# Two back transforms of a pair on four row groups, and an order of the loop by pairs

**Trace summary.** One profiled execution on the slowest core, in us unless ns is written; L12 is line 12 of the kernel. 1 busy time (PEld: TensorE's weight loads), 2 busy tenths in 40 slices (PEclk: granted clock), 3 DMA queues, 4 the chain that ended last, 5 costly groups with the idle time before them and its releaser, 6 DMA issues.

```text
span 241.1 us, 8750 instructions; the slowest of 8 cores (236.0 to 241.1 us)
## 1 busy us (share of the span) xinstructions
PE 226.9 (94%) x3871; PEld 147.4 (61%) x3871; DVE 151.5 (63%) x377; ACT 118.7 (49%) x235; POOL 100.5 (42%) x100
## 2 busy tenths in 40 slices
PE   8999999999999999999999999999999789999791
PEld 4688856556786465668756556975443464575461
DVE  7076227764644967475378754455985777877784
ACT  2074228771744787455378754635863502812130
POOL 6000082570095065107044630499997232532322
PEclk9999579999999999999999999999999988999997
DMA  6932005270000445100018540000000000000001
GB/s 117 301 94 59 0 1 151 116 217 7 5 3 3 129 134 167 64 5 3 3 35 375 203 135 4 3 3 3 3 3 0 0 3 0 1 3 0 0 3 22
DMA packets 3623, 14.33 MB, mean 59 GB/s; under 512 B 996, under 2 KB 1313, under 8 KB 3458
## 3 DMA queue, kind: packets, MB, share of 16 engines
q1 hardware_dynamic: 3500, 13.68, 18.0%
q10 hardware_dynamic: 86, 0.09, 0.2%
HBM read 13.64 MB, written 0.13 MB: 57 GB/s over the span
## 4 chain that ended last, share of the span: by engine, by line
PE 81%; DVE 9%; ACT 6%; issue 2%; POOL 1%; DVEq 0%
PE banks_d L777 5%; PE banks_b L777 5%; PE banks_c L777 5%; PE banks_a L777 4%; PE banks_d L572 4%; PE banks_b L572 3%; PE banks_b L829 2%; PE banks_b L731 2%; PE banks_d L796 2%; PE banks_c L796 2%; PE banks_a L796 2%; PE banks_b L696 2%; PE banks_d L696 2%; PE banks_c L696 2%; PE banks_a L696 2%; PE banks_a L731 2%
## 5 line engine op out<-in xcount | busy, mean ns | idle before, releaser
L424 POOL TENSOR_TENSOR q_full<-pack_rest,q_w_spread 128x1024 f32<-128x1024 f32 x3 | 5.8, 1926 | 38.6 <-ACT q_w_spread L1078 26.3
L444 POOL CAST gs_h<-mode_products 128x384 f16<-128x384 f32 x18 | 9.0, 502 | 26.2 <-ACT mode_products L1098 26.2
L1046 ACT ACTIVATE s_block_diagonal<-s_spectrum 32x384 f32<-32x384 f32 x24 | 12.5, 522 | 13.5 <-DVE s_spectrum L1168 9.5
L446 POOL TENSOR_TENSOR gs_l<-mode_products,gs_h 128x384 f16<-128x384 f32 x18 | 18.0, 998 | 1.4
L572 PE MATMUL banks_b<-zeros 128*128 128x512 f16 x54 | 14.8, 405 | 0.0
L1115 ACT ACTIVATE s_block_diagonal<-banks_c 64x256 f16<-64x256 f32 x8 | 2.9, 376 | 22.5 <-PE banks_c L917 22.4
L1244 DVE SCALAR_TENSOR_TENSOR r_l<-banks_b,r_h 128x512 f16<-128x512 f32 x16 | 10.3, 686 | 5.3 <-ACT r_h L1088 5.3
L1244 DVE SCALAR_TENSOR_TENSOR r_l<-banks_c,r_h 128x512 f16<-128x512 f32 x16 | 10.3, 686 | 4.2 <-ACT r_h L1088 4.2
L522 POOL TENSOR_TENSOR s_block_diagonal<-s_block_diagonal,minus_half 128x2 f32<-128x2 f32 x8 | 5.6, 694 | 17.5 <-DVE s_block_diagonal L1292 17.4
L1244 DVE SCALAR_TENSOR_TENSOR r_l<-banks_a,r_h 128x512 f16<-128x512 f32 x16 | 10.3, 685 | 3.8 <-ACT r_h L1088 3.8
L1244 DVE SCALAR_TENSOR_TENSOR r_l<-banks_d,r_h 128x512 f16<-128x512 f32 x16 | 10.3, 686 | 3.5 <-ACT r_h L1088 3.4
(11 more groups left out here) (388 smaller groups left out, 722.8 us busy)
## 6 DMA issues: line engine op xcount, KB each, us to landing
mode_weights<-in_w_modes SPq DMA_DIRECT2D x12, 768.0 KB, 5.0
mode_weights<-in_split SPq DMA_DIRECT2D x1, 2024.0 KB, 8.6
head_acc<-in_x_head SPq DMA_DIRECT2D x8, 64.0 KB, 4.1
pack_half<-in_half SPq DMA_DIRECT2D x1, 312.0 KB, 3.6
pack_token<-in_token SPq DMA_DIRECT2D x1, 298.0 KB, 4.7
pack_last<-in_last SPq DMA_DIRECT2D x1, 256.0 KB, 4.9
pack_rest<-in_rest SPq DMA_DIRECT2D x1, 201.0 KB
pack_fwd<-in_fwd SPq DMA_DIRECT2D x1, 160.0 KB, 3.4
```

The source lines that it names most:

```text
L444: P.tensor_copy(y_spectrum(t, 0, n), t.g_full[n % 2]).then_inc(gp_high, 1)
L446: P.tensor_tensor(y_spectrum(t, 1, n), t.g_full[n % 2], y_spectrum(t, 0, n), ALU.subtract).then_inc(gp_low, 1)
L1046: A(placed(t.s_bd[:, g], k), spread(t, g, k), cp).then_inc(bd_act, 1)
```

**Starting point.**

| what | us |
|---|---|
| time, median of 2 runs | 253.1 (252.48 to 253.72) |
| the profiled execution: its time | 242.99 |
| span of its slowest core, core 7 | 241.1 |
| spans of its eight cores | 236.0 to 241.1 |
| TensorE matmuls busy | 226.9 (94%) |
| VectorE busy | 151.5 (63%) |
| ScalarE busy | 118.7 (49%) |
| GpSimd busy | 100.5 (42%) |

**Computes.**

```python
for i in range(4):                                   # L = 4 layers, 32 channels, 64 x 64 images
    x_ft = rfft2(h, norm="ortho")                    # 24 kx (12 low, 12 high) and 12 ky are kept
    out_ft[:, :, :12, :12]  = einsum('bixy,ioxy->boxy', x_ft[:, :, :12, :12], w_lo)
    out_ft[:, :, -12:, :12] = einsum('bixy,ioxy->boxy', x_ft[:, :, -12:, :12], w_hi)
    x1 = irfft2(out_ft, norm="ortho")
    x1 = relu(conv1x1(x1, w1_w[i], w1_b[i]))
    x1 = conv1x1(x1, w2_w[i], w2_b[i])
    h = h + x1
h = conv1x1(relu(conv1x1(h, q1_w, q1_b)), q2_w, q2_b)
h = h + attention0(layernorm(h)); h = h + experts0(layernorm(h))
h = h + attention1(layernorm(h)); h = h + experts1(layernorm(h))
```

**Modification.** In layers 0 to 2 the loop goes by pairs. `u_pair` issues the six steps of the even unit and, three steps behind (`STAGGER`), the six of the odd unit, which uses the other two groups of 32 rows and the other two banks; `u_product` is left for layer 3. The x transform of pair p + 1 stands ahead of the back transforms of pair p instead of behind its first unit. The forward transforms of a pair go one behind the other after the back transforms of the pair that follows. ScalarE and VectorE take their parts in the order that fits this. No product is added or left out.

```diff
@@ -29,6 +29,7 @@
 D, E, TILES = 64, 8, 4
 GT = TILES * 128
 STREAMS = 2
+STAGGER = 3
 ST = TILES // STREAMS
 SC = ST * 128
 
@@ -749,17 +750,44 @@
                                           start=(step == 0), stop=(step == 2))
                     last.then_inc(t_ps, 1)
 
+                def u_step(l, n, step):
+
+                    if step == 0:
+                        pe.wait_ge(t_high, 2 * (l * OG // 2 + n // 2 + 1))
+                        if n == 1 and l == 0:
+
+                            pe.wait_ge(grid_sb, 1)
+                        elif n == 1:
+
+                            pe.wait_ge(q_out, 2 * l)
+                    if step == 4:
+                        pe.wait_ge(t_low, 2 * (l * OG // 2 + n // 2 + 1))
+                    a, b, k = [(a, b, k) for a, b in ((0, "h"), (0, "l"), (1, "h")) for k in range(2)][step]
+                    for i in range(2):
+                        if step == 0 and n >= 2:
+
+                            pe.wait_ge(r_low, 2 * (l * OG + n - 2) + i + 1)
+                        own = slice(32 * (2 * (n % 2) + i), 32 * (2 * (n % 2) + i) + 32)
+                        last = mm(u_banks(l, n)[i], c["inv_y_" + b][own, 128 * k:128 * k + 128], t.t1[a][own, n // 2 % 2, k], start=(step == 0), stop=(step == 5))
+                        if step == 5:
+                            last.then_inc(u_ps, 1)
+
+                def u_pair(l, p):
+
+                    for at in range(6 + STAGGER):
+                        if at < 6:
+                            u_step(l, 2 * p, at)
+                        if at >= STAGGER:
+                            u_step(l, 2 * p + 1, at - STAGGER)
+
                 def u_product(l, n):
 
 
                     pe.wait_ge(t_high, 2 * (l * OG // 2 + n // 2 + 1))
-                    if n == 1 and l == 0:
-
-                        pe.wait_ge(grid_sb, 1)
-                    elif n == 1:
+                    if n == 1:
 
                         pe.wait_ge(q_out, 2 * l)
-                    if l == L - 1 and n == 0:
+                    if n == 0:
                         pe.wait_ge(ld_last, 16)
                     for step, (a, b, k) in enumerate((a, b, k) for a, b in ((0, "h"), (0, "l"), (1, "h")) for k in range(2)):
                         if step == 4:
@@ -768,12 +796,8 @@
                             if step == 0 and n >= 2:
 
                                 pe.wait_ge(r_low, 2 * (l * OG + n - 2) + i + 1)
-                            if l < L - 1:
-                                own = slice(32 * (2 * (n % 2) + i), 32 * (2 * (n % 2) + i) + 32)
-                                w = c["inv_y_" + b][own, 128 * k:128 * k + 128]
-                            else:
-                                own = slice(64 * i, 64 * i + 64)
-                                w = c["inv_q_" + b][own, 128 * (2 * k + n % 2):128 * (2 * k + n % 2) + 128]
+                            own = slice(64 * i, 64 * i + 64)
+                            w = c["inv_q_" + b][own, 128 * (2 * k + n % 2):128 * (2 * k + n % 2) + 128]
                             last = mm(u_banks(l, n)[i], w, t.t1[a][own, n // 2 % 2, k], start=(step == 0), stop=(step == 5))
                             if step == 5:
                                 last.then_inc(u_ps, 1)
@@ -880,17 +904,24 @@
                     if l == 0:
                         head_grid()
                     fill(l, 6, 3)
-                    for n in range(OG):
-                        u_product(l, n)
-                        if n % 2 == 0 and n // 2 + 1 < OG // 2:
-                            t_product(l, n // 2 + 1)
-                        if n >= 1 and l < L - 1:
-                            g_product(l, n - 1)
-                        if n >= 3 and l == L - 1:
-                            q_product_last((n - 3) // 2, (n - 3) % 2)
                     if l < L - 1:
+                        for p in range(OG // 2):
+                            if p + 1 < OG // 2:
+                                t_product(l, p + 1)
+                            u_pair(l, p)
+                            if p > 0:
+                                g_product(l, 2 * p - 2)
+                                g_product(l, 2 * p - 1)
+                        g_product(l, OG - 2)
                         fill(l + 1, 2)
                         g_product(l, OG - 1)
+                    else:
+                        for n in range(OG):
+                            u_product(l, n)
+                            if n % 2 == 0 and n // 2 + 1 < OG // 2:
+                                t_product(l, n // 2 + 1)
+                            if n >= 3:
+                                q_product_last((n - 3) // 2, (n - 3) % 2)
                 for p in (2, 3):
                     for i in range(1 if p == 2 else 0, 2):
                         q_product_last(p, i)
@@ -1081,23 +1112,38 @@
                         act.wait_ge(q_ps, l * OG)
                         for h in range(2):
                             A(t.sums[:, 2 + h] if l == 1 else t.crossed[:, h], q_banks(l - 1)[2 + h], cp).then_inc(q_act, 1)
-                    for n in range(OG + 1):
-                        if n < OG:
-                            for h in range(2):
-                                act.wait_ge(u_ps, 2 * (l * OG + n) + h + 1)
-                                A(t.r[0][:, n, h], u_banks(l, n)[h], ACT.Relu).then_inc(r_high, 1)
-                        if n % 2 == 0 and n // 2 + 1 < OG // 2:
-                            t_high_part(l, n // 2 + 1)
-                        if n >= 1 and l < L - 1:
-                            act.wait_ge(g_ps, l * OG + n)
-                            g = g_banks(l)[(n - 1) % 2][:, 0:BQ * 96].rearrange("p (n o) -> p n o", o=O4)
-                            if n - 1 < GP:
-                                if n >= 3:
-
-                                    act.wait_ge(gp_low, l * GP + n - 2)
-                                A(t.g_full[(n - 1) % 2], g, cp, scale=GS_SCALE / G_SCALE).then_inc(g_full, 1)
-                            else:
-                                A(y_spectrum(t, 0, n - 1), g, cp, scale=GS_SCALE / G_SCALE).then_inc(g_high, 1)
+                    def r_high_part(n):
+                        for h in range(2):
+                            act.wait_ge(u_ps, 2 * (l * OG + n) + h + 1)
+                            A(t.r[0][:, n, h], u_banks(l, n)[h], ACT.Relu).then_inc(r_high, 1)
+
+                    def g_out(n):
+                        act.wait_ge(g_ps, l * OG + n + 1)
+                        g = g_banks(l)[n % 2][:, 0:BQ * 96].rearrange("p (n o) -> p n o", o=O4)
+                        if n < GP:
+                            if n >= 2:
+
+                                act.wait_ge(gp_low, l * GP + n - 1)
+                            A(t.g_full[n % 2], g, cp, scale=GS_SCALE / G_SCALE).then_inc(g_full, 1)
+                        else:
+                            A(y_spectrum(t, 0, n), g, cp, scale=GS_SCALE / G_SCALE).then_inc(g_high, 1)
+
+                    if l < L - 1:
+                        for p in range(OG // 2):
+                            if p + 1 < OG // 2:
+                                t_high_part(l, p + 1)
+                            r_high_part(2 * p)
+                            r_high_part(2 * p + 1)
+                            if p > 0:
+                                g_out(2 * p - 2)
+                                g_out(2 * p - 1)
+                        g_out(OG - 2)
+                        g_out(OG - 1)
+                    else:
+                        for n in range(OG):
+                            r_high_part(n)
+                            if n % 2 == 0 and n // 2 + 1 < OG // 2:
+                                t_high_part(l, n // 2 + 1)
                 for s in range(STREAMS):
                     for h in range(2):
                         act.wait_ge(head_sum, 2 * s + h + 1)
@@ -1237,17 +1283,26 @@
                     if l > 0:
                         head_sum_out(0)
                         head_sum_out(1)
-                    for n in range(OG + 1):
-                        if n < OG:
-                            for h in range(2):
-                                dve.wait_ge(r_high, 2 * (l * OG + n) + h + 1)
-                                V.scalar_tensor_tensor(t.r[1][:, n, h], u_banks(l, n)[h], 0.0, t.r[0][:, n, h], ALU.max, ALU.subtract).then_inc(r_low, 1)
-                        if n % 2 == 0 and n // 2 + 1 < OG // 2:
-                            t_low_part(l, n // 2 + 1)
-                        if n - 1 >= GP and l < L - 1:
-                            dve.wait_ge(g_high, l * (OG - GP) + n - GP)
-                            V.scalar_tensor_tensor(y_spectrum(t, 1, n - 1), g_banks(l)[(n - 1) % 2][:, 0:BQ * 96].rearrange("p (n o) -> p n o", o=O4), GS_SCALE / G_SCALE,
-                                                   y_spectrum(t, 0, n - 1), ALU.mult, ALU.subtract).then_inc(g_low, 1)
+                    def r_low_part(n):
+                        for h in range(2):
```

(18 more changed lines are left out.)

**Predicted.** TensorE bounds the loop before; afterwards ScalarE needs about 4.2 to 4.3 us a pair, TensorE about 4.2. Overlap savings less later start and longer tail leave 0.5 us a layer, 1.5 in all: 251.5 us, range 247.0 to 255.0.

**Effect.** Faster: a run takes 3.6% less time than it did.

The changed kernel took 245.06 us (median of 11 runs, 241.97 to 249.4), the kernel before 253.67 us (median of 10, 251.0 to 255.89). The ratio is 0.9635, 95% interval 0.9506 to 0.9765: 3.65% less time. Medians are over all timed runs; ratios leave out those in which one die was disturbed.

What follows compares the result with a forecast made beforehand.

Steps and rivals of the forecast that it cites:

- no change as the likeliest: Whole kernel: time within 2% of before, chance 0.78; faster by over 2% 0.17, slower by over 2% 0.05.
- 1.5 us in all: Layers 0 to 2: each layer's last copy comes about 0.5 us earlier, 1.5 us together.
- a later start: Start of each layer: x transform of pair 1 waits ahead of the first back transform; unit 0 ends about 1.4 us later.
- a longer tail: End of each layer: two forward transforms and their copies stand behind the last pair, adding about 1.5 us.
- 0.5 us a layer net: Layers 0 to 2: last unit's back transform about 2 us earlier, the layer's last copy about 0.5 us earlier.
- the turns that were forecast: Inverse-y loop: next pair needs both low parts of the first, 1.30 us each, behind one of the x transform.
- the 0.65 of three steps: Each pair: unit two laid over unit one from its fourth step removes three steps, 0.65 us.
- about 4.2: Inverse-y loop: TensorE's need per pair with the overlap, in us, beside ScalarE's about 4.2 to 4.3.
- The overlap: Back transforms of a pair: expected to work on four row groups, as head products do; 7.8 us if TensorE stayed the bound.
- The x transform ahead: Layer start: x transform of pair 1 waits for pair 0's low part until 79.26 us; first back transform had begun at 78.66.
- The way to the slower side: Pairwise loop: ScalarE and VectorE wait by turns, start and tail cost 1 us more a layer; 255 us, under 1% slower.

**Why the prediction was wrong.**

The prediction was 251.5 us with a range of 247 to 255, no change as the likeliest; measured were 245.06 against 253.67 us, a ratio of 0.9635 (0.9506 to 0.9765).

**The main cause.** The time is that of the slowest of eight cores, and before the change the slowest cores ran much of layer 0's loop with TensorE at half clock. In one such core (252.7 us) the clock fell at 24.7 us, in layer 0's multiplications by w1, ahead of the loop, and came back at 58.8 us; 22.6 us of the loop passed at half clock, while TensorE was the engine that everything waited for (a back transform took 2.67 us there, 1.40 at full clock). In the slowest core of the changed kernel (244.4 us) it fell in the same place and came back at 41.4 us, 1 us behind the start of the first back transform (the y transform of one unit). Layer 0 took 59.7 us in the one and 51.8 in the other: 7.9 of the 8.3 us between them. With the change in layer 0 alone the kernel took 245.8 us, against 253.8 before (ratio 0.9722, 0.9636 to 0.9809), so nearly all of the gain lies there. Two moves at the loop's start shorten the stretch, each for itself. With only the x transform of the second pair put ahead of the first back transform, and the first two back transforms kept apart, 4 of 48 cores were at 249 to 254.5 us; in a traced core the clock came back 1.0 us into the first back transform. With only the first two back transforms of layer 0 put side by side, none of 48 cores was above 246.6 us; no trace shows the clock coming back there, and TensorE also has short waits behind them (2.76 us busy in 3.70), which may have a part in it. Before, 64 of 240 were at 247.7 to 258.3. The change does not keep the clock from falling: its slowest core still spent 17.1 us at half clock, and layer 0 took 51.8 us there against 43.8 at full clock.

**The step that failed.** The prediction added up full-clock durations along one layer, for three layers ("1.5 us in all"), and took that as the change of the measured time. The sum has no term for the clock. That the time before (253.1 us) was 10 us over the profiled execution (242.99 us) was known and was passed over. So was the page's row of the granted clock, with a half-clock stretch early in layer 0 of core 7 (23.5 to 33.7 us), which cost that core 4 to 5 us even though it ended ahead of the loop (layer 0 took it 49.0 us, the others 44.4 to 44.9). Here the profiled execution, 4% under the timed ones, left out what made the timed ones slow. The medians lie 8.6 us apart, and of that the sum had a term only for the full-clock part.

**The full-clock sum was right in its mechanism, low in size.** Predicted were a later start, a longer tail and 0.5 us a layer net; measured were 43.9 us for layer 1 before and 43.1 after, 0.8 us, so some 2.4 us instead of 1.5. Counted from the layer's first mixing product, the first back transform began 1.4 us later (forecast 1.4 later for the end of unit 0), the last one ended 2.1 us earlier (forecast about 2), and the layer's last copy came 0.8 us earlier (forecast 0.5): the tail grew by 1.3 us, not 1.5. The chain shows the turns that were forecast: 0.59 us of waiting for the low part ahead of the x transform, then four low parts of 2.5 us between TensorE's pieces. One figure of the sum is a little off: 5.0 us a pair less the 0.65 of three steps leaves TensorE 4.35 us, not about 4.2.

**The overlap.** That the four row groups would work side by side was right. That it takes an order of issue laid three steps apart was wrong: with the odd unit issued behind the whole even one, the first odd unit still began 0.51 us after the even one (0.50 with the three steps), and the kernel took 243.9 us (241.8 to 248.3) against 245.2 (242.2 to 246.6), no difference that these few runs can tell. Layer 1 took 42.8 us against 43.1, and three full-clock layers 130.5 against 130.2. TensorE lays one over the other when nothing stands between them and the banks are free; in the second and fourth pairs most of the odd unit ran behind the even one. In turn the issue three steps apart lets TensorE wait for four low parts in two pairs (2.5 us each), where the plain order waited for two (1.3 us) in one. With a forward transform between the units of a pair, and the x transform ahead, a layer took 44.8 us, 2.0 more; how much of that is the overlap and how much the order of the forward transforms (two behind a pair instead of one behind each unit) was not taken apart.

**The x transform ahead.** The prediction counted it as a loss at the start of a layer, and at full clock it is: alone in all three layers it made a layer 44.8 us instead of 43.9. Yet alone it gave a ratio of 0.9778 (0.972 to 0.9836), by the clock: no half-clock stretch of its profiled execution outlasted 40.8 us (there too the first two back transforms had nothing between them). And the two back transforms side by side cannot do without it: with the x transform behind the pair, TensorE waited for it in each layer (47.5 us a layer), lost its clock there for mostly 6.8 us, and the ratio was 1.0174 (1.0072 to 1.0275).

**The way to the slower side** (ScalarE and VectorE waiting on each other by turns, 255 us) did not come in the changed kernel. The order with the x transform behind the pair came out there, at 256.5 us, but by another path: TensorE waited for the x transform's high part, which stood on ScalarE behind four relu parts, and then lost its clock.

**What stays open.** By what measure TensorE's clock comes back: the runs show which orders shorten the stretches and on how many cores, not why. The long stretches of before were seen whole on two profiled cores; those of the other cores, and that there are none with the two back transforms side by side, are inferred from span and mean clock. Nor is it shown what in or around the multiplications by w1 lets the clock fall; with every order of the loop it fell on some core at 22.4 to 25.1 us.

**What to carry to other kernels.**

Ahead of any sum, compare the profiled execution with the timed ones: where they lie 4% apart, look at each core's granted clock, and ask which stretch is at half clock and what takes twice as long for it. Half clock costs double where TensorE is the bound (2.67 us for a back transform of 1.40), so an order of work that gets the clock back at the start of the densest loop can be worth more than the instructions it saves. Matmuls on separate row groups need only stand next to each other, with their banks free, to run side by side. Count what that saves behind the engines that empty PSUM: here 0.8 us a layer stayed of the 2.6 that the overlapped steps take.

**What the runs showed of the hardware.**

The clock fell while TensorE was busy. In the kernel before it was busy for 9.62 of the 9.70 us ahead of the fall to half, and then for all of the 34.1 us at half clock. The Trainium skill, "TensorE: Matmul & The Clock Gate", section What's actually happening, says that the default state is throttled and that activity releases the throttle, with two levels, 1.2 and 2.4 GHz. The two levels agree with all records here. That an array goes to the low one when idle, as its table has it, fits the kernel with the x transform behind the pair (4.27 us busy in 6.10 ahead of the fall) but not the fall in the multiplications by w1, nor the 34.1 us; there the measurement decides, and being busy in the profile is not all that the clock follows. The eight cores run the same program, and yet in one execution some held full clock through layer 0 (236 to 237 us) while another lost it for 34 us (252.7 us): which cores lose it differs within one execution and from one to the next, and the kernel's time is that of the worst of the eight.

TensorE started matmuls on free row groups ahead of earlier ones that waited for theirs: without the stagger all 12 matmuls of unit 0 stood first in the program and ran from 74.84 to 76.3 us, and unit 1 began at 75.35, ahead of the last six of them (from 75.50 on). The page "TensorEngine Tiling (Array Packing)" of the Trainium skill, section Key Properties, says that tiles operate independently and that different ones can run matmuls in parallel; the trace agrees. Its section PSUM Bottleneck says that tiling speeds up TensorE but not the emptying of PSUM; the trace agrees there as well, with 2.5 us of low parts in the chain of a pair.

The order by pairs has a small cost in the clock: cores that had held it at 24 us could lose it in the loop of layer 0, behind its short waits, for 6.8 us (4 of the 16 cores in two profiled executions). Core 0 of the changed kernel, by windows, before the fall and in it:

```profile
31.70:36.50 4.80, 3.89 (x64) 1.85 (x65) 3.97 (x7) 4.13 (x8) 1.43 (x1) 1.00 0.49 142
36.50:43.30 6.80, 6.80 (x99) 4.19 (x95) 3.77 (x7) 3.98 (x8) 2.47 (x4) 0.50 0.44 136
```

Layer 0 took 47.1 us there, against 43.8 to 44.5 at full clock. That core still took 238.0 us, so it doesn't set the time.
